# A priority table per family and stage in the list scheduler that orders a five-engine kernel

### What is the reference?

```python
x = x + 0.5 * L0_ffn(layernorm(x))    # F1: mixture of 8 experts, width 512, top 2 of a softmax
x = x + L0_attn(layernorm(x))         # A:  gated linear recurrence over 256 tokens, width 192
x = x + 0.5 * L0_ffn(layernorm(x))    # F2: the same weights as F1
x = x + 0.5 * L1_ffn(layernorm(x))    # G1: 16 experts, width 128, top 4 within 2 of 4 groups
x = x + L1_attn(layernorm(x))         # B:  causal attention, 16 heads of 8, ALiBi, 8 sequences of 256
x = x + 0.5 * L1_ffn(layernorm(x))    # G2: the same weights as G1

# one expert of F1/F2 and of G1/G2
y += weight[token, e] * ((silu(x @ Wgate[e]) * (x @ Wup[e])) @ Wdown[e])
```

### What does the change do?

One fixed bonus of -40 for the dense layer's matmuls becomes a table: pieces are grouped into families, a family has a value per part, and the part is the job (sparse layer), the chunk (recurrence, attention), the dense part 0 to 7, or the pair of layer and chunk (norms). The value is added to the piece's urgency when `place()` picks; a family and part that are not in the table get 0. `NEAR`, which was 0, goes. Dependences, banks and the code of the pieces are as they were; the three dense matmuls are now at the values of the row `dense`.

```diff
--- before.py
+++ after.py
@@ -338,8 +338,69 @@
     return [ends, exps, tops, qkv]
 
 
-NEAR = 0.
-BONUS = dict(g_gate=-40., g_up=-40., g_down=-40.)
+
+FAMILIES = dict(
+    dense=('g_gate', 'g_up', 'g_down'),
+    weigh=('g_weigh', 'g_wbc'),
+    hidden=('g_mul', 'g_scale', 'g_silu', 'g_tanh'),
+    f_send=('f_scatter',),
+    f_fetch=('f_gather', 'f_comb'),
+    f_blocks=('f_gate', 'f_up', 'f_down', 'f_xturn'),
+    f_gates=('f_wg', 'f_wu', 'f_silu', 'f_mul', 'f_yout', 'f_xcopy'),
+    f_route=('f_logits', 'f_lg', 'f_top', 'f_index', 'f_gap', 'f_hot', 'f_count', 'f_base', 'f_pos', 'f_blocks', 'f_gates'),
+    recur=('rec_project', 'rec_gates', 'rec_keep', 'rec_half', 'rec_value', 'rec_input', 'rec_scan', 'rec_down', 'rec_add'),
+    route=('g_logits', 'g_exp', 'g_sigmoid', 'g_groups', 'g_choose', 'g_top', 'g_places', 'g_weights', 'route_turn', 'route_out'),
+    ends=('g_sum', 'g_turn', 'g_add'),
+    scores=('att_max', 'att_exp', 'att_shift', 'att_pv'),
+    heads=('att_gather', 'att_turn', 'att_out', 'att_norm', 'att_turn_out', 'att_add'),
+    keys=('att_qk', 'att_v', 'att_qk_split', 'att_v_out', 'att_qk_hi'),
+    softmax=('att_max_out', 'att_shift_out', 'att_exp_out', 'att_pv_out'),
+    norm=('ln_stats', 'ln_rstd', 'ln_scale', 'ln_turn', 'ln_hi', 'ln_lo', 'ln_copy'),
+    splits=('w_split', 'wa_split', 'aug_split', 'vpad_clear', 'bo_add', 'setup', 'pool_setup'),
+)
+FAMILY = {name: family for family, names in FAMILIES.items() for name in names}
+REST = 0
+FAVOUR = dict(
+    dense={0: -12, 1: -8, 2: -94, 3: -111, 4: -153, 5: -161, 6: 125},
+    weigh={2: 31, 3: -18, 5: 40, 6: -10, 7: 10},
+    hidden={0: -40, 1: 150, 2: 40, 3: 14, 4: -100, 5: -24, 6: -150, 7: -80},
+    f_send={0: 150, 1: -150, 2: 40, 3: -40},
+    f_fetch={1: -40, 2: -80, 3: 20},
+    f_blocks={0: -80, 1: -2, 2: -158, 3: 20},
+    f_gates={0: 40, 2: -40, 3: -35},
+    f_route={0: -42, 1: 10, 2: 67, 3: 20},
+    recur={0: 146, 2: 8},
+    route={0: -49, 1: -80, 3: -10, 4: -24, 5: -141, 6: -150, 7: -40},
+    ends={0: -30, 1: -10, 2: -156, 3: -163, 4: 40, 5: 10, 6: -20, 7: 150},
+    scores={0: -20, 1: -40, 2: 9, 3: 20},
+    heads={0: 20, 1: 151, 2: -17, 3: 10},
+    keys={0: 20, 1: 150, 2: 10, 3: -3},
+    softmax={0: 147, 2: -80, 3: -9},
+    norm={('F1', 0): 10, ('F1', 1): 10, ('F1', 2): 138, ('F1', 3): 10, ('F2', 0): -20, ('F2', 2): -75, ('F2', 3): -10, ('A', 0): 29, ('A', 1): -10, ('A', 2): 10, ('A', 3): 155, ('G1', 0): -86, ('G1', 1): 19, ('G1', 2): 150, ('G1', 3): -25, ('G2', 0): -10, ('G2', 1): 150, ('G2', 2): 20, ('G2', 3): 15, ('B', 0): 58, ('B', 1): 66, ('B', 2): 168, ('B', 3): -152},
+    splits={0: 28, 1: -40, 2: 23, 3: 40},
+)
+
+
+def part_of(piece):
+
+    name, n = piece[0], piece[1] if len(piece) > 1 else 0
+    if name.startswith("ln_"):
+        return piece[1:]
+    for starts, names in ((N0, ("f_gate", "f_up", "f_down", "f_wg", "f_wu", "f_silu", "f_mul")),
+                          (M0, ("f_xturn", "f_xcopy", "f_yout")), (Q0, ("f_scatter", "f_gather", "f_comb"))):
+        if name in names:
+            return job_of(starts, n)[0]
+    if name in ("f_logits", "f_lg"):
+        return JOB_OF[piece[1:]]
+    if name in ("g_gate", "g_up", "g_down", "g_weigh", "g_wbc", "g_mul", "g_scale", "g_silu", "g_tanh"):
+        return n // E1
+    return n
+
+
+def favour(piece):
+    if piece[0] not in FAMILY:
+        return REST
+    return FAVOUR.get(FAMILY[piece[0]], {}).get(part_of(piece), 0)
 
 
 def queues_of(lanes):
@@ -403,8 +464,8 @@
         assert best, (left, [q[1][q[2]] for q in queues if q[2] < len(q[1])][:12], held)
         pick = []
         for e, heads in best.items():
-            soon = min(at for at, _ in heads) + (NEAR if e != "SP" else 0.)
-            pick.append(max((h for h in heads if h[0] <= soon), key=lambda h: (urgent[h[1][1][h[1][2]][0]] + BONUS.get(h[1][1][h[1][2]][0][0], 0.))))
+            soon = min(at for at, _ in heads)
+            pick.append(max((h for h in heads if h[0] <= soon), key=lambda h: urgent[h[1][1][h[1][2]][0]] + favour(h[1][1][h[1][2]][0])))
         at, q = min(pick, key=lambda h: h[0])
         e, queue, k = q
         piece = queue[k][0]
```

### Where does the old version spend its time?

How to read it: one execution, slowest core, us unless ns; L and a number is a source line. 1 busy time by engine, 2 the same in 40 slices (tenths; PEclk the granted TensorE clock), 3 DMA queues, 4 the chain that set the end, 5 groups by cost and what they waited for, 6 DMA issues and landing times. The chain is left out here.

```text
span 920.0 us, 15889 instructions
## 1 busy us (share of the span) xinstructions
PE 828.4 (90%) x5416; PEld 628.8 (68%) x5416; DVE 580.5 (63%) x1540; ACT 382.7 (42%) x632; POOL 328.3 (36%) x318
## 2 busy tenths in 40 slices
PE   3179988994999599999979999999999999999998
PEld 2179987894889599965556566656666666565665
DVE  5454457762876276656875875886697668764632
ACT  1034444441543155422325445554545554555432
POOL 2670043137302741048642232332242222324554
PEclk9999998997999799999999999999999999999999
DMA  9931121013101322124321121111112111222332
GB/s 318 349 107 47 56 66 34 24 47 106 49 23 51 116 64 73 37 71 133 95 59 58 48 59 47 58 50 58 48 47 59 54 48 51 72 58 78 107 118 69
DMA packets 64438, 71.57 MB, mean 78 GB/s; under 512 B 5972, under 2 KB 44388, under 8 KB 64360
## 3 DMA queue, kind: packets, MB, share of 16 engines
q1 hardware_dynamic: 53944, 58.73, 20.6%
q0 software_dynamic: 4096, 8.40, 3.1%
q10 hardware_dynamic: 6320, 3.43, 1.3%
HBM read 55.99 MB, written 14.55 MB: 77 GB/s over the span
## 5 line engine op out<-in xcount | busy, mean ns | idle before, releaser
L1122 POOL TENSOR_TENSOR hid<-hid,wbc 128x512 f32<-128x512 f32 x128 | 164.8, 1291 | 338.5 <-DVE hid L1410 334.6
L1298 DVE TENSOR_TENSOR f_hid<-pu,f_gt 128x512 f32<-128x512 f32 x92 | 63.5, 690 | 84.4 <-PE pu L729 65.6
L969 ACT ACTIVATE f_gt<-pg 128x512 f32<-128x512 f32 x92 | 55.0, 597 | 148.5 <-PE pg L729 148.3
L819 PE MATMUL py<-hid,w_dn 128*128 128x512 f32 x224 | 116.6, 606 | 0.0
L1410 DVE SCALAR_TENSOR_TENSOR hid<-pu,b,gate 128x512 f32<-128x512 f32 x112 | 83.6, 746 | 40.1 <-ACT gate L1003 26.9
L729 PE MATMUL pg<-xT,wcur 128*128 128x128 f32 x736 | 104.0, 287 | 2.9 <-ACT xT L952 2.7
L729 PE MATMUL pu<-xT,wcur 128*128 128x128 f32 x736 | 102.4, 284 | 3.1 <-DVE f_hid L1298 2.9
L757 PE MATMUL py<-wf,f_hid 128*128 x736 | 98.9, 278 | 5.3 <-DVE yb L1305 5.1
L729 PEld LDWEIGHTS pg<-xT,wcur 128*128 128x128 f32 x736 | 95.8, 203 | 6.1 <-ACT xT L952 4.2
L729 PEld LDWEIGHTS pu<-xT,wcur 128*128 128x128 f32 x736 | 93.9, 199 | 7.3 <-issue 6.9
L757 PEld LDWEIGHTS py<-wf,f_hid 128*128 128x128 f32 x736 | 90.6, 193 | 7.3 <-issue 7.1
(11 more groups left out here) (235 smaller groups left out, 1554.0 us busy)
## 6 DMA issues: line engine op xcount, KB each, us to landing
wbc<-w_scr SPq DMA_DIRECT2D x128, 256.0 KB, 3.1
wf<-in_wf SPq DMA_DIRECT2D x8, 768.0 KB, 13.3
xb<-sorted_x SPq DMA_DIRECT2D x20, 256.0 KB, 3.0
sorted_y<-yb SPq DMA_DIRECT2D x20, 256.0 KB, 2.3
sorted_x<-mpad ACTq DMA_DIRECT2D x2, 1472.0 KB, 24.2
w_in<-in_wg SPq DMA_DIRECT2D x4, 512.0 KB
x<-in_x SPq DMA_DIRECT2D x4, 256.0 KB, 6.9
w_dn<-in_wg SPq DMA_DIRECT2D x4, 256.0 KB
```

The source lines that it names most:

```text
L819: nc.tensor.matmul(sum_of(j), w_dn[:, i, :], hid[:, n % 4, :], start=False, stop=i == E1 - 1).then_inc(down_mm, 1)
L969: nc.scalar.activation(f_gt[:, n % 2, :], pg[0][:, :], ACT.Silu).then_inc(f_silud, 1)
L1122: nc.gpsimd.tensor_tensor(hid[:, n % 4, :], hid[:, n % 4, :], wbc[:, n % 4, :], ALU.mult).then_inc(weighted, 1)
L1298: tt(f_hid[:, n % (FLAG + 1), :], pu[0][:, :], f_gt[:, n % 2, :], ALU.mult).then_inc(f_muld, 1)
```

### What were the times without the change?

| what | before |
|---|---|
| median of 3 executions | 921.82 us (919.56 to 923.2) |
| profiled execution, own time | 921.79 us |
| its span in the profile | 920.0 us |
| PE busy | 828.4 us, 90% |
| PEld / DVE / ACT / POOL busy | 628.8 / 580.5 / 382.7 / 328.3 us |
| mean granted clock of TensorE | 0.974 |

### Faster or slower?

New time over old: 0.9959, so close to no change.

The changed kernel takes 917.5 us (median of 20 executions, 911.76 to 922.26) against 921.2 us (20 executions, 919.15 to 923.32). The ratio is 0.9959, 95% interval [0.9947, 0.9971]: 3.7 us faster. The profiled execution took 914.66 us, 2.8 us under its median, so the profiled pair shows more (920.0 to 912.9 us of span) than the order is worth.

What follows compares the result with a forecast made beforehand. The prediction took TensorE to bound the kernel almost everywhere. Savings of 8 (loads of sorted rows), 2 (clock), 2 (dense layer) and 1 us (first 50 us) made 13 us, from 921.8 to 909 us, range 894 to 925.

Steps and rivals of the forecast that it cites:

- The bound: Whole kernel: TensorE's 828.4 us of work stay; a new order can move only its idle time, 91.6 of 920.0 us.
- The four places: TensorE's idle time: 37.6 us in the first 50, 11.6 at 200-235, 10.4 at 300-330, 10.7 at 400-500 us.
- The failed step: Third and fourth sparse jobs' starts: gathers go behind scatters, loads of sorted rows start earlier, 8 of 20.5 us saved.
- The dense layer's 2 us: Dense layer's waits for hidden tiles, 9.5 us: chunks 2 to 5 lose priority, 0 and 1 gain; 2 us saved.
- The clock's 2 us: Third and fourth sparse jobs' starts, clock 0.80 and 0.77: a shorter gap gives back about 2 us on 43 busy.
- The first 50 us: Kernel's start, bound by input, with 37.6 us of TensorE idle time: 1 us saved.
- The other side: In-order queues behind a late piece: three new 4.6 us waits, nothing won at job starts, 936 us; slower by over 0.5%: 0.17.

Runs made afterwards that it cites:

- second comparison: The changed kernel run again without edit, on the same chip as the run with one copy moved: 916.98 us, ratio 0.996 to the old kernel.
- early part of the table alone: Changed kernel, with the table used only until the last sparse block is placed, then the old -40 on the three dense matmuls: 923.63 us, ratio 1.0035.
- late part alone: Changed kernel, with the old -40 bonus until the last sparse block is placed and the table only after that: 921.33 us, ratio 1.0004.

### Why was the prediction wrong?

The prediction was 909 us, 13 us faster; the kernel became 3.7 us faster (921.2 to 917.5 us, and 921.0 to 917.0 in a second comparison). The main cause of the small gain: the new order moves TensorE's idle time and does not lower its total. It was 91.6 us and is 90.8 us, and in a second pair of profiles 90.9 and 92.0 us. Of 5.1 us won at the start of the fourth sparse job, 2.5 us went at once into new waits on the way there, and 2.5 us came back from 330 to 400 us.

**The bound.** It was said that TensorE bounds the kernel, that its work stays, and that a new order can only move its idle time, least of all from 500 to 800 us. The instructions did stay, 5416 matmul records in either profile, and from 500 to 800 us 2.7 us of idle time became 0.8, which repeats. But the busy time did not stay at 828.4 us: it is 822.1 us, while the idle time, said to be all that an order can move, kept its total. The four places in which the idle time was said to lie hold 70.3 of the 91.6 us; one of the stretches left out, 330 to 400 us with 1.7 us, is where new waits came.

**The failed step: the gathers and scatters.** The table was said to put the gathers of one job behind the scatters of the next on a GpSimd that is busy for 26.7 of 35 us, and to start the loads earlier by that, for 8 of 20.5 us. But the old order already had all 16 scatters of a job ahead of the gathers of the job before, and the changed table left them there. Of its 26.7 busy us in the 35 at the start of the third job, about 12 were 13 scatters and the rest nearly all gathers that already stood behind them. Ahead of the third and fourth job's first scatter it was idle for 13.8 and 15.8 us, waiting for the slots that VectorE computes (the numbers of the rows that the scatters write to); the timeline of the old kernel says so, and a busy sum over 35 us can't. So the wait of the third job stayed at 11.0 us (10.9 before). The fourth job's slots came 2.3 us earlier and its predecessor's blocks ended 2.7 us later, which cut that wait from 9.6 to 4.5 us. Of the 2.7 us, 2.5 were new idle time on the way, so the blocks of the third job that the table held back hardly served as filler. Both waits together lost 5.0 us for the 8 that were put down, and not by gathers that moved. In the old kernel VectorE works on the routing of the third job from 187.1 us until the slots are there at 195.8 us, with pieces of the running blocks in between; whether an order that keeps these apart would start the chain sooner was not tried.

That the chain of scatters does set these waits was shown by halving it in both jobs (half of the sorted rows stale, TensorE's work unchanged): the two waits fell from 15.5 to 4.1 us and the time from 917.5 to 908.8 us. The 4.1 us left are another limit that the prediction did not see: SyncE issues the first load of the third job only behind the store of the last results of the job before (210.3 and 209.8 us). So at the third job, by an estimate from these waits, an earlier chain alone could win about 7 of the 11.0 us. The Trainium skill, page "DMA: Bandwidth & Descriptors", section "SWDGE vs HWDGE vs iDMA", says that for a DMA of GpSimd software on that engine computes the descriptors; by that, each scatter costs GpSimd's own time, and the trace agrees with 0.96 us busy and 0.30 us ahead of the next.

**What was won did not stay won.** The prediction counted the shorter wait as time off the end. It had new waits to pay for: while the recurrence runs beside the third job's blocks, a copy of sparse results came late on VectorE, behind a scan and other pieces, and cost 4.2 us, and from 330 to 400 us VectorE was late with the sparse hidden tiles (4.2 us for 1.3). With that one copy moved forward, its wait fell to 1.2 us, a wait of 2.6 us for a norm came, and the kernel took 918.3 us beside 917.0 us. With the table used for the sparse part alone, the fourth job's wait was short all the same (4.5 us) and the kernel took 923.6 us, 2.5 us more than the old one.

**The dense layer's 2 us.** The waits for its hidden tiles did fall, from 9.3 to 7.3 us between 400 and 500 us, but a wait of 3.0 us for the attention's added rows and 1.1 us more for a norm came in the same stretch: 1.2 us more idle time in the first profile and 0.2 to 0.3 us in the second, not 2 us less.

**The clock's 2 us.** They were expected at the two job starts, and there nothing repeats. TensorE's busy time at the lower of its two levels, 1.2 GHz, behind the two waits was 13.3 us in the old order's first profile and 11.2 us in its second; in the new order's two it is 9.7 and 12.0 us. At half speed that gives back 1.8 us in the first pair and costs 0.4 us in the second. Over the whole span it was 31.4 and 31.7 us, and is 21.7 and 25.4 us. Half of the difference, 3.0 to 5.0 us, is an estimate of what it gives back in the profiled executions: more than forecast, but nearly all of it ahead of 200 us and behind 330 us. These profiles overstate it: both of the old order ran at a mean of 0.974 and both of the new one at 0.981, while 0.977 is the commonest in either. The mean granted clock is a poor measure of the cost, as it also counts half-clock stretches in which TensorE idles. At the same mean of 0.977 the old order takes 921.1 us (42 executions) and the new one 917.4 us (13). The Trainium skill, page "TensorE: Matmul & The Clock Gate", section "Terms", puts the penalty at about the throttled time times one minus the ratio. By that the old order would lose half of the 47.8 us at half clock, an estimate of 23.9 us; the trace agrees for the busy part alone, 31.4 of these 47.8 us, which makes it an estimate of 15.7 us. That busy time does double there is shown: eight matmuls of one group took 1.06 us at 206.4 us, at full clock, and 2.07 us at 222.2 us, at half.

**The first 50 us.** One us was expected from them; the idle time there went from 37.6 to 38.1 us (in the second pair from 37.6 to 38.1 us again). The new order, profiled twice, differs by 2.4 us of idle time in its first 200 us.

**The other side.** The way to a slower kernel, in-order queues caught behind a late piece, was named with 936 us. It happened in part: the 4.2 us behind the late copy are such a wait. The early part of the table alone did end slower than the old order, with 923.6 us, but such waits are not shown to be the reason: its idle time was 92.3 us against 91.6, and 32.0 us ran at 1.2 GHz against 31.4.

**Where the 3.7 us come from.** The table works as one piece. Its early part alone costs 2.5 us (ratio 1.0035 [1.0021, 1.0048]), its late part alone gives nothing (1.0004 [0.9991, 1.0016]), both together gain 3.7 us. From 500 to 800 us the late part leaves 5.5 us of idle time behind the old first half and 0.8 us behind the new one. In the profiles the gain is not idle time but shorter busy time: 828.4 and 829.0 us before, 822.1 and 823.0 us after. Part of it is the clock, as above. With half-clock time counted at full speed there is still a fall, from 812.7 and 813.1 us to 811.2 and 810.3 us. A part may be the first matmuls of the queries' and keys' projections, the same within 0.1 us in the second profile of either order:

```profile
L668 PE MATMUL pmax<-a_hi,wa_hi 128*128 128x512 f32 x16 | 9.7, 606 | 0.0
```

```profile
L729 PE MATMUL pmax<-a_hi,wa_hi 128*128 128x512 f32 x16 | 6.9, 428 | 3.0 <-DVE aug_r L1248 3.0
```

The first is the old kernel's group, the second the new one's (busy us, mean ns | idle ahead): 16 matmuls, 9.7 to 6.9 us. A little of that is the clock, as the old order has one of them at 469.6 us, at 1.2 GHz. How the 3.7 us of the medians divide between idle time, clock and such busy time stays open: only profiled executions show it, and these took 914.7 and 916.8 us in the new order, 2.8 and 0.2 us under their medians. Why the early part needs the late one was not isolated beyond the idle time it leaves.

### What carries over to other kernels?

Before a priority is credited with moving one family ahead of another on an engine, read that engine's order and its idle time ahead of the first piece: an engine that is busy for 76% of a stretch can still have waited 14 us just before it. A wait that is shortened ahead of a fixed chain on other engines is worth only what the next stretch does not ask for again, so sum the idle time by stretch rather than by the wait that shrank. Values found together for a whole schedule should be tried and judged together; neither half of this table keeps any of the gain.

### What did the runs show of the hardware?

One and the same program on one core varied from 911.8 to 922.3 us in 20 executions, and its time broadly followed the mean granted clock: 922.3 us at 0.972, 917.5 us at 0.977 (mean of eight), 911.8 us at 0.983. The old order spread over 919.2 to 923.3 us only. In the new order's profile the clock fell to 1.2 GHz during waits of 4.2 and 4.5 us, which ended at 264.0 and 315.7 us (columns as above, of these stretches alone):

```profile
263.10:269.90 6.80, 5.93 (x28) 5.93 (x29) 3.70 (x8) 1.60 (x3) 0.00 (x0) 0.50 0.14 41
314.30:321.10 6.80, 4.72 (x21) 4.32 (x22) 0.00 (x0) 1.71 (x3) 1.69 (x2) 0.50 0.60 173
```

In the old order one also came at 688 us, where TensorE's waits from 670 to 691 us add up to 0.3 us:

```profile
687.90:691.30 3.40, 3.40 (x13) 2.50 (x12) 1.78 (x6) 1.48 (x2) 1.09 (x1) 0.50 0.23 62
```

It stood at 687.4 us in the second profile of that program, so it belongs to the order of the work there; what brings it was not tried.
